# The low parts of one dense pass made in two halves of 512 columns each

**Profiler page.** The page is one execution under the profiler, slowest core; times in us unless marked ns, Lnnn a source line. Parts: engine busy times, 40 slices in busy tenths (PEclk is TensorE's granted clock), DMA queues, the critical chain, the costliest instruction groups (busy, mean ns, idle before and its releaser), DMA issues.

```text
span 1384.5 us, 17725 instructions
## 1 busy us (share of the span) xinstructions
PE 1225.8 (89%) x6014; PEld 966.9 (70%) x6014; DVE 1158.2 (84%) x1092; ACT 908.2 (66%) x1057; POOL 214.0 (15%) x270
## 2 busy tenths in 40 slices
PE   4686788989997999999995697979899999999997
PEld 4575677777885666666663575757678888888886
DVE  4476788888983999999999586868788888899997
ACT  3454555667774656566564576767787777777875
POOL 0000000000000000111111858485720000000000
PEclk8689999999998999999997898989999999999999
DMA  9999999978760636455456877877759999699993
GB/s 378 418 413 378 354 341 353 356 296 335 280 236 9 235 121 233 146 182 197 142 216 246 317 273 280 304 275 300 277 204 360 377 365 379 242 359 386 394 382 141
DMA packets 72244, 397.44 MB, mean 287 GB/s; under 512 B 6400, under 2 KB 19456, under 8 KB 50176
## 3 DMA queue, kind: packets, MB, share of 16 engines
q1 hardware_dynamic: 53952, 342.24, 65.1%
q10 hardware_dynamic: 14144, 46.14, 8.3%
q0 software_dynamic: 4096, 8.40, 1.8%
HBM read 325.45 MB, written 71.30 MB: 287 GB/s over the span
## 4 chain that ended last, share of the span: by engine, by line
PE 44%; DVE 6%; POOL 6%; issue 6%; ACT 3%; DMA 2%; ACTq 0%; DVEq 0%; POOLq 0%
PE ps L493 9%; PE ps L494 9%; PE ps L498 9%; POOL work L1239 6%; PE ps L599 3%; PE ps L601 3%; PE ps L600 3%; PE ps L602 3%; PE ps L583 3%; DMA work<-scaled_rows,near_idx 2%; DVE top_val L1038 2%; DVE top_idx L1041 2%; ACT work L871 1%; DVE low L979 1%; ACT high L736 1%
## 5 line engine op out<-in xcount | busy, mean ns | idle before, releaser
L979 DVE TENSOR_TENSOR low<-stream,high 128x1024 fp32r<-128x1024 f32 x384 | 455.6, 1219 | 44.9 <-ACT high L736 34.3
L736 ACT ACTIVATE high<-stream 128x1024 fp32r<-128x1024 f32 x384 | 400.3, 1057 | 99.3 <-PE ps L498 87.4
L493 PE MATMUL ps<-high,op_hi 128*128 128x512 f32 x768 | 308.9, 402 | 42.3 <-ACT high L736 42.0
L494 PE MATMUL ps<-high,op_lo 128*128 128x512 f32 x768 | 302.9, 394 | 0.0
L498 PE MATMUL ps<-low,op_hi 128*128 128x512 f32 x768 | 240.2, 394 | 15.3 <-DVE low L979 15.3
L493 PEld LDWEIGHTS ps<-high,op_hi 128*128 128x128 f32 x768 | 146.7, 191 | 75.0 <-ACT high L736 43.2
L803 ACT ACTIVATE stream<-ps 128x1536 f32<-128x1536 f32 (+1 forms) x96 | 125.7, 1311 | 110.7 <-PE ps L602 75.6
L467 PE MATMUL ps<-ident,stream 128*128 128x128 f32 x1024 | 148.0, 301 | 47.4 <-ACT work L712 38.7
L1239 POOL DMA_INDIRECT work<-scaled_rows,near_idx x128 | 172.6, 1349 | 88.0 <-issue 39.6
L498 PEld LDWEIGHTS ps<-low,op_hi 128*128 128x128 f32 x768 | 145.4, 190 | 49.2 <-DVE low L979 18.7
L467 PEld LDWEIGHTS ps<-ident,stream 128*128 128x128 f32 x1024 | 134.1, 157 | 63.0 <-ACT work L712 44.0
(11 more groups left out here) (114 smaller groups left out, 1421.6 us busy)
## 6 DMA issues: line engine op xcount, KB each, us to landing
stream<-adjT SPq DMA_DIRECT2D x104, 2048.0 KB, 7.7
stream<-in_adj SPq DMA_DIRECT2D x32, 2048.0 KB, 15.0
adjT<-work ACTq DMA_DIRECT2D x40, 1024.0 KB, 8.3
stream<-in_adj SPq DMA_DIRECT2D x24, 1024.0 KB, 5.8
adjT<-stream SPq DMA_DIRECT2D x24, 1024.0 KB, 6.6
stream<-adjT SPq DMA_DIRECT2D x4, 1024.0 KB, 7.0
xs<-in_x SPq DMA_DIRECT2D x8, 256.0 KB, 15.0
scaled_rows<-work ACTq DMA_DIRECT2D x4, 512.0 KB, 6.4
```

Source lines behind the costliest of these rows:

```text
L493: mm(bank(par), op_hi[op][:, cols], a_hi, start=s == 0 and m == 0, stop=False)
L494: mm(bank(par), op_lo[op][:, cols], a_hi, start=False, stop=False)
L736: act_fn(high[:, s % RING, :], stream[:, UNITS[k][s // SPU], (s % SPU) * SW:(s % SPU + 1) * SW], ACT.Copy).then_inc(high_made, 1)
L979: v.tensor_tensor(low[:, s % RING, :], stream[:, UNITS[k][s // SPU], (s % SPU) * SW:(s % SPU + 1) * SW], high_f[:, s % RING, :], ALU.subtr ...
```

**Old kernel.**

- time, median of 3: 1387.06 us (1379.95 to 1388.11)
- the profiled execution: 1386.26 us, span 1384.5 us
- TensorE matmul busy: 1225.8 us (89%)
- VectorE busy: 1158.2 us (84%)
- ScalarE busy: 908.2 us (66%)
- GpSimd busy: 214.0 us (15%)
- 825 to 850 us: PE 24.15, DVE 22.75, ACT 19.45, POOL 21.04 us busy, clock 1.00
- 850 to 875 us: PE 16.49, DVE 14.86, ACT 13.37, POOL 19.05 us busy, clock 0.80
- 1025 to 1200 us: PE 174.17, DVE 154.22, ACT 136.59, POOL 0 us busy, clock 1.00

**Reference program.**

```python
def _lap_mul(A, x):
    d = 1.0 / jnp.sqrt(jnp.sum(A, axis=-1))
    return d[:, None] * (A @ (d[:, None] * x))

# layer 0 (sigma = 1, k = 4)
z = leaky_relu(_lap_mul(A, x) @ W1 + b1, 0.1)
sq = jnp.sum(z * z, axis=-1)
d2 = jnp.maximum(sq[:, None] + sq[None, :] - 2.0 * (z @ z.T), 0.0)
S = jnp.exp(-jnp.sqrt(d2 + 1e-10) / 2.0)
S = jnp.where(ranks_of(S) < 4, S, 0.0)      # the four nearest of each row
x = layernorm(x + _lap_mul(S + A, x) @ W2 + b2)
# layer 1
h = relu(A @ (x @ W1) + b1)
h = relu(A @ (h @ W2) + b2)
x = layernorm(x + h)
```

**Modification.** In the first of the three passes (k = 1) VectorE makes the low part of each step by two subtractions of 128 x 512 instead of one of 128 x 1024. The semaphore that hands the low part to TensorE is raised once, by the second. Passes 2 and 3 keep one instruction.

```diff
 KEPT = 2
+LOW_PARTS = {1: 2, 2: 1, 3: 1}
 NK = 4
...
                         dve.wait_ge(high_made, SUBS * p + (SUBS * NC * k + s + 1))
-                        v.tensor_tensor(low[:, s % RING, :], stream[:, UNITS[k][s // SPU], (s % SPU) * SW:(s % SPU + 1) * SW],
-                                        high_f[:, s % RING, :], ALU.subtract).then_inc(low_made, 1)
+                        for h in range(LOW_PARTS[k]):
+                            n0, n1 = h * SW // LOW_PARTS[k], (h + 1) * SW // LOW_PARTS[k]
+                            last = v.tensor_tensor(low[:, s % RING, n0:n1],
+                                                   stream[:, UNITS[k][s // SPU], s % SPU * SW + n0:s % SPU * SW + n1],
+                                                   high_f[:, s % RING, n0:n1], ALU.subtract)
+                        last.then_inc(low_made, 1)
```

**Outcome.** The kernel now needs 1.6% less time.

The changed kernel took 1364.09 us (median of 6, 1361.96 to 1365.33), the kernel before 1386.3 us beside it (median of 6). The ratio is 0.9843, 95% interval 0.982 to 0.9866: faster by 22 us. The profiled execution's span went from 1384.5 to 1360.0 us.

What follows compares the result with a forecast made beforehand. The first dense pass was taken to wait, every second chunk, for GpSimd's gathers, slowed by VectorE. Three waits give 12 to 15 us, first and last 4 to 6 us, less a few us of fixed times: net 18 us, 1369 us, range 1352 to 1388.

Steps and rivals of the forecast that it cites:

- The main cause: First dense pass behind the search: every second chunk, it waits for how fast GpSimd issues sixteen gathers, which depends on VectorE.
- a gather gets through only where one VectorE instruction ends: Gathers beside back-to-back low parts: a slow one takes 1.96 us and repeats every 2.27 us, two low parts.
- halves double these ends: Low parts of the first dense pass: with 512-column halves a gather would repeat every 1.25 to 1.85 us.
- The gain per gather: Sixteen gathers, 1.80 us each: 0.25 to 0.3 us off each, so 4 to 5 us of the 8.36 us wait.
- The number of waits: First dense pass: three such waits give 12 to 15 us, the first and last ones another 4 to 6 us.
- The price: VectorE's 128 low parts: about 0.08 us added fixed time each, 10 us, mostly in slack and idle time.
- The way to a slower kernel: Gathers gain nothing, VectorE passes most of its added 10 us to TensorE: 1395 us; slower by over 1%: 0.10.

**Why the prediction was right.**

The forecast was 1369 us, 18 us less than before; it took 1364.09 us, 22 us less. The direction and the cause held; two sizes and one part of the reasoning did not.

**The main cause.** The pass waited for GpSimd's indirect gathers in every second chunk, and with whole low parts each gather behind the sums took 1.96 us where it takes 0.94 us beside an idle VectorE. In halves these gathers take 0.94 us. The sixteen gathers of a chunk behind which the pass waited went from 28.7 to 21.8 us, VectorE's wait for the second weighed half from 8.36 to 1.19 us, and two chunks from 65.4 to 58.2 us. That the gain comes through the gathers alone is shown by leaving them out: with whole low parts and no gathers the kernel took 1356.4 us, with halves and no gathers 1358.2 us, so the 22 us are gone where there is nothing to wait for.

**Why halves help the gathers.** The forecast said that a gather gets through only where one VectorE instruction ends, and that halves double these ends. The first part held. The second is not what decides: it matters whether an end comes when the gather is ready, and its own cycle beside an idle VectorE is 1.25 us (0.94 us and 0.30 us of issue). In the row of whole low parts that starts at 824.80 us, the ends are worked out from the repeat of 1.135 us. A gather from 829.41 to 831.37 us ends 0.81 us behind the end of a low part at 830.56 us. The next gather begins at 831.68 us; by the same 0.81 us of its 0.94 us it needs an end at about 831.81 us (an estimate). One has just gone by, at 831.70 us, so it waits for the next at 832.83 us, and ends 0.82 us behind that, at 833.65 us. So gathers there repeat every 2.27 us, two low parts:

| each low part in a row | its repeat, no gathers beside | beside gathers | a gather | gathers repeat |
|---|---|---|---|---|
| 1024 columns | 1.135 us | 1.135 us | 1.96 us | 2.27 us, every second end |
| 512 and 512 | 1.204 us | 1.245 us | 0.94 us | 1.25 us, every second end |
| 1008 and 16 | 1.21 us | 1.25 us | 0.94 us | 1.25 us |
| one of 1136 | 1.255 us | 1.253 us | 0.95 us | 1.25 us, every end |
| 448 and 448 (128 columns left out) | 1.07 us | 1.07 us | 1.30 us | 1.60 us, every third end |

One longer instruction, with half as many ends as the halves, freed the gathers in the row; two shorter ones freed them less. That rules out both the count of ends and the length of the instruction as the whole reason, and leaves the repeat. The kernel before shows it too. In its first chunk VectorE takes up whole low parts at 772.89, 774.25 and 775.61 us, one in 1.36 us, as ScalarE's high parts come, and the gathers there take 1.02 to 1.06 us:

```profile
774.51 1.06 ACT L736 ACTIVATE high<-stream 128x1024 fp32r<-128x1024 f32 x1 [0.29 <-PE ps L498]
...
775.23 1.06 POOL L1239 DMA_INDIRECT work<-scaled_rows,near_idx  x1 [0.30 <-issue]
...
775.87 1.06 ACT L736 ACTIVATE high<-stream 128x1024 fp32r<-128x1024 f32 x1 [0.30 <-PE ps L498]
```

The kernels in two pieces that fill 1024 columns don't have the gather's repeat of themselves: alone they are 0.04 to 0.05 us short of it, and beside gathers VectorE's row is drawn out to it. The whole row is 0.11 us short and keeps its repeat, and there the gathers wait. Why VectorE gives way in the one and GpSimd in the other, and where between 1.135 and 1.204 us the edge lies, no run shows.

**The length counts elsewhere.** Between the normalisation's instructions low parts come one by one, and there a gather waits for the one in flight, so a short one is better. With 1008 and 16 columns the gathers in the row were as fast as with halves, but most of those that met a low part elsewhere took 1.6 to 1.9 us, one in most chunks 2.16 us, sixteen took up to 25.4 us, and the kernel took 1373.6 us. That is 9 us less than the 1382.9 us measured beside it for the kernel before. 768 and 256 columns gave 1363.4 us, like halves. From the first gather to the last second sum the kernel with 1008 and 16 columns takes 245.1 us, that with one instruction of 1136 columns 243.6 us, before 257.6 us and after 234.2 us: 12.6 and 14.1 of the 23.4 us. So, as an estimate from these passes and the 9 us, about half of the gain comes from the rows of low parts, and the rest goes with instructions of 768 columns or less.

**The gain per gather** was forecast at 0.25 to 0.3 us and was 0.43 us ((28.7 - 21.8) / 16). The forecast had put the repeat between two and three halves (1.25 to 1.85 us); it was two halves, the best case. So all of the wait went but the 1.19 us that stand in undisturbed chunks too, not 4 to 5 of its 8.36 us.

**The number of waits** was forecast at three with a first and a last one. The row of ScalarE's waits for gathered rows shows three, but one of them is the first chunk's, which the forecast counted again; two were full ones between other chunks (8.36 and 8.28 us on VectorE). The two full ones gave 6.3 and 6.2 us, the first 4.3 us, the last 3.7 us. Too many waits and too little for each partly made up for each other.

**The price** was forecast at 0.08 us for each low part, 10 us in all, mostly hidden, and that held: the busy time of the low parts went from 455.6 to 465.5 us, 9.9 us more. In a row with no gathers beside it is 0.07 us (2 x 0.602 - 1.135), beside gathers 0.11 us (2 x 0.622 - 1.135). Without gathers it shows as 0.8 us a chunk in the trace, 197.5 against 203.0 us from the first sum of the first chunk to that of the last; in the times the two kernels are not apart. The way to a slower kernel, that the gathers gain nothing and VectorE passes its price on, did not come about, since the gathers gained.

**The Trainium skill beside it.** The Trainium skill, page "SBUF — State Buffer", section "SBUF: two separate sides", says that VectorE and GpSimd share a pair of SBUF ports as an exclusive lock that is held for the whole instruction. By that rule, the traces agree: a gather beside a row of whole low parts takes 1.96 us, beside an idle VectorE 0.94 us, and in the rows of low parts its repeat is a whole number of VectorE's instructions, two whole ones, two halves, one of 1136 columns or three of 448. The same section names two-input VectorE instructions as holders only against a GpSimd instruction that reads SBUF; the low part has two SBUF inputs, and which access of the gather it was that waited no run here shows.

**What to carry to other kernels.**

Where GpSimd issues gathers beside a steady row of VectorE instructions on SBUF, compare the row's repeat with the gather's own cycle beside an idle VectorE. Here a row that repeats a little faster than that cycle (1.135 against 1.25 us) doubled the gather's time. Lengthening the instruction until the repeat reached the cycle (1.253 us) undid it, and so did splitting it in two (1.204 us, drawn out to 1.245 us beside the gathers); pieces that were shorter but missed the cycle (1.07 us for two) undid less. Pay the fixed time (0.07 us a split here) only where something waits for the gathers: here 10 us of VectorE's time bought 22 us of the kernel's.

**What had not been expected of the hardware.**

The wait also goes the other way. In the kernel after, GpSimd's addition of 128 x 1024 and VectorE's first sum meet, as the timelines of the two engines show:

```profile
778.23 2.40 POOL L1218 TENSOR_TENSOR xs<-xs,b_all 128x1024 f32<-128x1024 f32 x1
...
778.40 2.79 DVE L1146 TENSOR_TENSOR work<-work 128x512 f32<-128x512 f32 x1 [0.41 <-ACT work L872]
```

The sum takes 2.79 us instead of 0.69 us, 2.1 us more, and ends 0.56 us behind the addition. GpSimd's next gather waits for the sum and starts 0.83 us behind the addition, 0.16 us in the kernel before, whose sum was done before the addition began. With 768 and 256 columns, 1008 and 16, and one of 1136 the two meet as well, the sum takes 3.05 to 3.30 us and again ends 0.56 us behind the addition.

One gather in most chunks takes 2.0 to 2.2 us in every kernel with gathers but that of 768 and 256 columns (its longest is 1.66 us), always beside the low part that follows the normalisation's last instruction. In the kernel before:

```profile
838.42 2.06 POOL L1239 DMA_INDIRECT work<-scaled_rows,near_idx  x1 [0.30 <-issue]
...
838.45 1.22 DVE L979 TENSOR_TENSOR low<-stream,high 128x1024 fp32r<-128x1024 f32 x1
```

There it ends at 840.48 us, 0.81 us behind the low part, like the slow ones of the row. With halves it ran from 833.16 to 835.29 us beside two halves from 833.20 to 834.48 us: it ends 0.81 us behind the second and let the end of the first go by. The rule of one end per gather doesn't explain that; it stays open.
